# Cross-attention on one core: values of two batches projected inside the attention units

### Which function is being tuned?

```
q, kv   = layer_norm(x) , layer_norm(context)        # x, context: (4, 512, 256) fp32
qh      = heads(LN_q(x) @ w_q.T)                      # 16 heads of 16
kh, vh  = heads(LN_k(context) @ w_k.T), heads(LN_v(context) @ w_v.T)
attn    = softmax(qh @ kh.T / 4)                      # 512 x 512 for each batch and head
out     = x + concat(attn @ vh) @ w_fc.T + b_fc
```

### What was edited?

The values of batches two and three are projected in units 1 to 4, one piece in each (`LATE_VALUES`), into the bank of the output tiles; what they read is kept in a buffer of its own, `late_ctx`, and `ones` shares the memory of `f_sb`. Units 1 to 4 and 8 to 13 now share one order, `unit_with_more`, with new tables of banks and groups (five reductions of two banks in place of two in units 8 to 13, and in place of four in units 1 to 4). In unit 0 the first value product comes five tiles earlier. The outputs of units 13 and 14 are transposed by VectorE straight from PSUM, and ScalarE no longer copies them out. `warm_up` and the start of unit 0 no longer wait for values.

```diff
@@ tables of the third kind of unit
-              (5, 4, 0, 5, 1, 6, 3, 4, 6, 3, 1, 4, 6, 5, 1, 2))
+              (0, 2, 6, 4, 5, 6, 0, 6, 2, 6, 2, 5, 4, 5, 0, 1))
...
-             ((0, 2), (2, 1), (3, 2), (5, 1), (6, 1), (7, 1), (8, 1), (9, 1), (10, 1), (11, 1), (12, 1), (13, 1), (14, 1), (15, 1)))
-ROWS_BANK = (4, 6, 0)
-ROWS_AT = (8, 9, 5, 8)
+             ((0, 2), (2, 1), (3, 1), (4, 2), (6, 1), (7, 1), (8, 1), (9, 2), (11, 2), (13, 2), (15, 1)))
+ROWS_BANK = (4, 6, 5)
+ROWS_AT = (8, 9, 9, 8)
 FIRST_OUT = 8
+LATE_VALUES = 4
-FC_BANK = 5
+FC_BANK = 3
-LAST_BANK = (1, 4, 5, 6)
+LAST_BANK = (0, 1, 4, 6)
...
-        "SSMMSMMSMSTMSFSMMSMSMSSSSMMMSMSMMS")
+        "MMSSMSMSMMSSFSMMSSMMMTMSSSMMMMSSSS")
...
 def of_unit(u):
-    return min(u, 1) + (u >= FIRST_OUT)
+    return 0 if u == 0 else 2 if u <= LATE_VALUES or u >= FIRST_OUT else 1
@@ GpSimd
             minus_max_parts(0, 0, first=True)
-            pool.wait_ge(s_vev, 2 * (B - 1))
+            pool.wait_ge(s_vev, 2)
...
                     minus_max_parts(b, g)
+                    if g == 0:
+                        pool.wait_ge(s_vev, 2 * (b + 1))
                     stage_values(b, g)
@@ ScalarE
-                    nc.scalar.activation(lnT[:, n, f, :], bank[BANK["xcc"[n], b, f]], ACT.Identity,
+                    dst = late_ctx[:, b - 2, f, :] if n == 2 and b >= 2 else lnT[:, n, f, :]
+                    nc.scalar.activation(dst, bank[BANK["xcc"[n], b, f]], ACT.Identity,
...
             def unit_output(u):
                 act.wait_ge(s_pv, T * (u + 1))
-                if u >= UNITS * LAST + 2:
-                    act.wait_ge(s_turn, u - UNITS * LAST - 1)
-                elif u >= 2:
+                if u >= 2:
...
-            values(B - 1, 0)
-            values(B - 1, 1)
...
-                if FIRST_OUT <= u < WOVEN and m % TILES == 8:
-                    woven_output(u - FIRST_OUT)
-                if u and m % TILES == (5 if u < FIRST_OUT else 5 if u < WOVEN else 3):
+                if of_unit(u) == 2 and u < WOVEN and m % TILES == 6:
+                    woven_output(u - FIRST_OUT) if u >= FIRST_OUT else values(2 + (u - 1) // 2, (u - 1) % 2)
+                if 0 < u < WOVEN and m % TILES == 5:
                     unit_output(u - 1)
@@ VectorE
-                if u < UNITS * B - 1:
+                if u == UNITS * LAST:
                     dve.wait_ge(s_oev, u + 1)
                     nc.vector.transpose(turned[:, n, :], o_sb[:, n, :]).then_inc(s_turn, 1)
                 else:
@@ TensorE
                 if t == 0:
                     pe.wait_ge(s_vst, u + 1)
-                    if u:
+                    if u > UNITS * LAST + 1:
+                        pe.wait_ge(s_turn, u - UNITS * LAST)
+                    elif u:
                         pe.wait_ge(s_oev, u)
...
             def warm_up():
-                pe.wait_ge(s_vev, 2 * B)
+                pe.wait_ge(s_rest, 4 * B)
...
                 max_transpose(u + 1, mt_ps[rows_bank(u + 1)])
+                values_product(0)
                 maximum(5)
...
                 maximum(8)
-                values_product(0)
                 maximum(9)
...
-            def unit_with_output(u):
+            def unit_with_more(u):
...
-                output_tile(u - FIRST_OUT)
+                values(2 + (u - 1) // 2, (u - 1) % 2) if u < FIRST_OUT else output_tile(u - FIRST_OUT)
                 score(6)
...
             max_two(5)
-            values(2, 0)
             max_two(6)
             transposes(3, 0)
-            values(2, 1)
             max_two(7)
...
             max_two(13)
-            values(3, 0)
             max_two(14)
-            values(3, 1)
             max_two(15)
...
-            pe.wait_ge(s_vev, 2 * B - 1)
             first_unit()
-            for u in range(1, FIRST_OUT):
-                unit(u)
-            for u in range(FIRST_OUT, WOVEN):
-                unit_with_output(u)
+            for u in range(1, WOVEN):
+                unit_with_more(u) if of_unit(u) == 2 else unit(u)
```

More of the change, by code:

```diff
@@ L44 @@
               (2, 6, 3, 2, 6, 0, 6, 0, 5, 1, 5, 6, 4, 2, 5, 6),
-              (5, 4, 0, 5, 1, 6, 3, 4, 6, 3, 1, 4, 6, 5, 1, 2))
+              (0, 2, 6, 4, 5, 6, 0, 6, 2, 6, 2, 5, 4, 5, 0, 1))
 MAX_BANK = ((5, 1, 0, 6, 5, 0, 1, 2, 5, 0, 1, 2, 6, 5, 1, 4),
             (5, 0, 1, 4, 5, 2, 1, 4, 3, 2, 0, 3, 1, 0, 3, 4),
-            (1, 2, 6, 3, 4, 2, 0, 1, 2, 0, 5, 2, 0, 4, 6, 3))
+            (5, 4, 3, 0, 1, 2, 4, 5, 1, 3, 4, 0, 1, 2, 3, 6))
 MAX_PLACE = ((0, 8, 1, 9, 2, 3, 10, 11, 12, 4, 13, 5, 14, 6, 15, 7),
@@ L50 @@
              (0, 8, 9, 1, 2, 4, 3, 11, 10, 5, 12, 13, 14, 6, 7, 15),
-             (0, 8, 9, 1, 10, 2, 11, 3, 12, 4, 13, 5, 6, 14, 15, 7))
+             (8, 0, 9, 1, 2, 10, 11, 3, 12, 4, 13, 5, 6, 7, 14, 15))
 MAX_GROUP = (((0, 1), (1, 2), (3, 2), (5, 2), (7, 1), (8, 1), (9, 2), (11, 1), (12, 2), (14, 1), (15, 1)),
              ((0, 1), (1, 2), (3, 1), (4, 1), (5, 2), (7, 2), (9, 1), (10, 1), (11, 1), (12, 2), (14, 1), (15, 1)),
-             ((0, 2), (2, 1), (3, 2), (5, 1), (6, 1), (7, 1), (8, 1), (9, 1), (10, 1), (11, 1), (12, 1), (13, 1), (14, 1), (15, 1)))
@@ L55 @@
-ROWS_BANK = (4, 6, 0)
-ROWS_AT = (8, 9, 5, 8)
+             ((0, 2), (2, 1), (3, 1), (4, 2), (6, 1), (7, 1), (8, 1), (9, 2), (11, 2), (13, 2), (15, 1)))
+ROWS_BANK = (4, 6, 5)
+ROWS_AT = (8, 9, 9, 8)
 FIRST_OUT = 8
+LATE_VALUES = 4
 WOVEN_OUTS = WOVEN - FIRST_OUT
-FC_BANK = 5
+FC_BANK = 3
 AFTER = {WOVEN * T: WOVEN_OUTS, WOVEN * T + 4: WOVEN_OUTS + 1, WOVEN * T + 6: WOVEN_OUTS + 2}
-LAST_BANK = (1, 4, 5, 6)
+LAST_BANK = (0, 1, 4, 6)
 OUT_BANK = (2, 3)
-TAIL_BANK = (1, 4, 0, 5, 6, 2, 3)
+TAIL_BANK = (0, 1, 5, 4, 6, 2, 3)
@@ L64 @@
 UNIT = ("SSSMSSSMMMSMSTMMSMSSMMMSSSMMMSMMS",
         "MMSSSMSMSMSMMMMSSSTMSMSSSMMMSSSMM",
-        "SSMMSMMSMSTMSFSMMSMSMSSSSMMMSMSMMS")
+        "MMSSMSMSMMSSFSMMSSMMMTMSSSMMMMSSSS")
 FIRST = [("x", 0), ("q", 0), ("c", 0), ("k", 0), ("v", 0), ("x", 1), ("c", 1), ("q", 1)]
 LATER = [("k", 1, 0), ("k", 1, 1), ("v", 1, 0), ("x", 2, 0), ("x", 2, 1), ("v", 1, 1), ("c", 2, 0), ("c", 2, 1),
-         ("q", 2, 0), ("q", 2, 1), ("k", 2, 0), ("k", 2, 1), ("v", 2, 0), ("x", 3, 0), ("x", 3, 1), ("v", 2, 1),
-         ("c", 3, 0), ("c", 3, 1), ("q", 3, 0), ("q", 3, 1), ("max", 0, 0), ("k", 3, 0), ("k", 3, 1), ("v", 3, 0),
-         ("v", 3, 1)]
+         ("q", 2, 0), ("q", 2, 1), ("k", 2, 0), ("k", 2, 1), ("x", 3, 0), ("x", 3, 1),
+         ("c", 3, 0), ("c", 3, 1), ("q", 3, 0), ("q", 3, 1), ("max", 0, 0), ("k", 3, 0), ("k", 3, 1)]
@@ L141, in turns @@
             else:
-                order.append(("out", u - FIRST_OUT))
+                order.append(("out", u - FIRST_OUT) if u >= FIRST_OUT else ("value", u - 1))
     for m in range(WOVEN * TILES, ALL):
@@ L153, in bank_of @@
     kind, n = slot
-    return {"score": score_bank, "max": max_bank, "rows": rows_bank, "out": out_bank}[kind](n)
+    return {"score": score_bank, "max": max_bank, "rows": rows_bank, "out": out_bank, "value": lambda v: FC_BANK}[kind](n)
 TURNS = turns()
@@ L188, in build @@
         heat = sb("heat", [P, S], BF16)
-        ones = sb("ones", [2 * MROWS, S])
         xin = sb("xin", [P, B * T, DM])
@@ L213, in build @@
         f_sb = sb("f_sb", [P, 2, DM])
+        ones = f_sb[0:2 * MROWS].rearrange("p a c -> p (a c)")
+        late_ctx = sb("late_ctx", [P, 2, FT, S])
         heads_out = cin[:, :, :].rearrange("p a b -> p (a b)").rearrange("p (h t) -> p h t", h=2)
@@ L265, in wait_bank @@
                 eng.wait_ge(s_mtev, n + 1)
+            elif kind == "value":
+                eng.wait_ge(s_vev, 2 * 2 + n + 1)
             elif n < WOVEN_OUTS:
@@ L505, in _ @@
                 stage_values(0, g, first=True)
-            pool.wait_ge(s_vev, 2 * B)
             for b in range(1, B - 1):
@@ L518, in _ @@
                 minus_max_parts(B - 1, g)
+                if g == 0:
+                    pool.wait_ge(s_vev, 2 * B)
                 stage_values(B - 1, g)
@@ L552, in values @@
                 nc.scalar.activation(v_all[:, bass.ds(b * T + 2 * k, 2)],
-                                     bank[BANK["v", b, k]].rearrange("p (t n) -> p t n", t=2), ACT.Identity)\
+                                     bank[BANK["v", b, k] if b < 2 else FC_BANK].rearrange("p (t n) -> p t n", t=2),
+                                     ACT.Identity)\
                   .then_inc(s_vev, 1)
@@ L569, in _ @@
                 first_parts(i, (2, 3))
-                values(i, 0)
+                if i < 2:
+                    values(i, 0)
                 transposed(i + 1, 0)
-                values(i, 1)
+                if i < 2:
+                    values(i, 1)
                 transposed(i + 1, 1)
@@ L776, in _ @@
             scale_unit(UNITS * LAST)
+            scale_unit(UNITS * LAST + 1)
             add_input(WOVEN_OUTS)
-            scale_unit(UNITS * LAST + 1)
+            scale_unit(UNITS * LAST + 2)
             add_input(WOVEN_OUTS + 1)
-            scale_unit(UNITS * LAST + 2)
```

(36 more changed lines are left out.)

### What does the profiler show before the change?

One profiled execution on the slowest core, in us unless ns is written; L12 is line 12 of the kernel. 1 busy time (PEld: TensorE's weight loads), 2 busy tenths in 40 slices (PEclk: granted clock), 3 DMA queues, 4 the chain that ended last, 5 costly groups with the idle time before them and its releaser, 6 DMA issues.

```text
span 248.0 us, 4181 instructions
## 1 busy us (share of the span) xinstructions
PE 240.4 (97%) x1318; PEld 108.8 (44%) x1319; DVE 206.2 (83%) x363; ACT 180.0 (73%) x353; POOL 49.9 (20%) x111
## 2 busy tenths in 40 slices
PE   8799999999999999999999999999999999999985
PEld 2348474463543343444343443434434343433444
DVE  4899798997767799999999999899998999981243
ACT  2275757257275698898988988888897898989730
POOL 2000000011020202014221424612437132053000
PEclk9999999999995899999999999999999999999999
DMA  6958799483570327344262545723527341113104
GB/s 184 337 142 319 212 292 345 161 268 122 203 183 5 99 77 193 100 141 139 63 182 68 149 134 149 192 77 125 146 81 192 113 149 27 36 61 131 44 0 169
DMA packets 26219, 36.02 MB, mean 145 GB/s; under 512 B 4390, under 2 KB 12838, under 8 KB 26198
## 3 DMA queue, kind: packets, MB, share of 16 engines
q1 hardware_dynamic: 26198, 35.77, 47.8%
HBM read 21.53 MB, written 13.73 MB: 142 GB/s over the span
## 4 chain that ended last, share of the span: by engine, by line
PE 77%; DVE 9%; DMA 6%; SPq 4%; ACT 2%; issue 1%; ACTq 0%; DVEq 0%
PE ps L876 26%; PE ps L836 20%; PE ps L863 17%; PE ps L893 5%; PE ps L806 3%; DMA q_rows<-parts 3%; SPq L322 3%; PE ps L815 2%; DVE xn L657 2%; DVE parts L665 1%; PE ps L896 1%; DMA xin<-x 1%; DVE neg_max L673 1%; DVE stats L629 1%; DMA k_rows<-parts 1%
## 5 line engine op out<-in xcount | busy, mean ns | idle before, releaser
L611 ACT ACTIVATE probs<-ps 128x512 f32<-128x512 f32 x256 | 134.7, 602 | 23.8 <-PE ps L863 21.7
L687 DVE TENSOR_REDUCE neg_max<-ps 128x1 f32<-128x512 f32 (+1 forms) x179 | 135.6, 818 | 11.5 <-PE ps L836 10.1
L836 PE MATMUL ps<-ks,qs 48*128 48x512 f32 x256 | 79.3, 456 | 0.3 <-DVE neg_max L673 0.2
L863 PE MATMUL ps<-qs,ks 51*128 51x512 f32 x256 | 76.7, 444 | 0.7 <-ACT v_all L552 0.3
L876 PE MATMUL ps<-probs,v_st 128*32 128x512 f32 x512 | 69.9, 618 | 1.1 <-ACT probs L611 0.9
L836 PEld LDWEIGHTS ps<-ks,qs 48*128 48x128 f32 x256 | 35.3, 187 | 45.7 <-issue 14.0
L863 PEld LDWEIGHTS ps<-qs,ks 51*128 51x128 f32 x256 | 36.9, 187 | 25.8 <-ACT probs L611 12.0
L461 POOL TENSOR_TENSOR m_parts<-neg_max,zeros 128x16 bf16<-128x16 f32 x16 | 3.6, 223 | 165.5 <-DVE neg_max L687 90.4
L673 DVE TENSOR_REDUCE neg_max<-ps 128x2 f32<-128x1024 f32 x16 | 19.3, 1219 | 4.7 <-PE ps L836 4.7
L538 ACT ACTIVATE lnT<-ps,lnc 128x512 f32<-128x512 f32 x24 | 16.9, 775 | 6.9 <-PE ps L796 6.9
L876 PEld LDWEIGHTS ps<-probs,v_st 128*32 128x32 f32 x512 | 10.3, 108 | 24.0 <-issue 19.6
(11 more groups left out here) (55 smaller groups left out, 146.3 us busy)
## 6 DMA issues: line engine op xcount, KB each, us to landing
q_rows<-parts SPq DMA_DIRECT2D x8, 512.0 KB, 3.3
k_rows<-parts SPq DMA_DIRECT2D x8, 512.0 KB, 3.0
qs<-q_rows SPq DMA_DIRECT2D x32, 128.0 KB, 2.7
ks<-k_rows SPq DMA_DIRECT2D x32, 128.0 KB, 3.0
unit_out<-o_sb SPq DMA_DIRECT2D x12, 256.0 KB, 2.3
cin<-context SPq DMA_DIRECT2D x4, 512.0 KB, 7.1
qs<-q_rows SPq DMA_DIRECT2D x32, 64.0 KB, 2.6
ks<-k_rows SPq DMA_DIRECT2D x32, 64.0 KB, 2.9
```

The costliest lines, as they stand in the source:

```text
L611: nc.scalar.activation(probs[:, q % 4, m % G, :], bank[score_bank(m)], ACT.Exp, scale=SCALE)\
L687: nc.vector.tensor_reduce(dst, src, AX.X, ALU.max, negate=True).then_inc(s_red, 1)
L836: r = nc.tensor.matmul(bank[max_bank(n)], qs[own, g, c, bass.ts(t, P)], ks[own, g, c, :], start=True, stop=True)
L863: nc.tensor.matmul(bank[score_bank(m)], ks[own, g, j // 2, bass.ts(t, P)], qs[own, g, j // 2, :], start=True, stop=True).then_inc(s_st, 1)
```

### How long did it take before?

| what | before |
|---|---|
| median of 3 runs | 248.21 us (247.07 to 248.22) |
| profiled execution, its own time / its span | 249.77 us / 248.0 us |
| TensorE busy | 240.4 us, 97% of the span |
| VectorE busy | 206.2 us, 83% |
| ScalarE busy | 180.0 us, 73% |
| GpSimd busy | 49.9 us, 20% |
| a reduction of maxima, one bank / two banks | 683 ns / 1219 ns |
| matmuls of the values, all eight pieces | 15.6 us busy |

### Faster or slower?

The kernel now needs 4.3% more time.

The changed kernel took 259.48 us (median of four runs, 256.51 to 260.96) against 248.15 us: 1.0431 times the time before, 95% interval 1.0362 to 1.0499. The forecast was 249.5 us in a range up to 252.0; the time lies far above it.

What follows compares the result with a forecast made beforehand. It took TensorE as full in units 1 to 4, with VectorE also holding the head's end: 248.2 - 1.3 + 5.0 - 0.9 + 0.0 - 0.8 - 0.5 = 249.7 us. It predicted 249.5 us, range 245.8 to 252.0.

Steps and rivals of the forecast that it cites:

- A unit with a piece at 11.3 us, +5.0 us for four: Units 1 to 4: TensorE already full, so each piece of values adds 1.25 us to a plain unit of 10.06 us.
- an order can absorb part of a piece: Units 1 to 4: a unit's order of work absorbs about 0.6 of an output tile's 1.06 us of TensorE.
- The head -1.3 us: Head's end: without batch three's pieces VectorE's gaps close, about 1.6 us for VectorE and 1.1 us for the first score.
- The pieces of batch two: Head: they stood where VectorE had unbroken work, so moving them gives back about nothing.
- I count zero: Clock in the first unit, mean 0.69: lighter head's end against early value product, net 0.0 us, uncertainty 2 us.
- Units 8 to 13 -0.9 us: Six units with outputs: VectorE, busy 9.87 of 10.44 us, gets lighter in the new order and may give 0.15 each.
- The tail -0.8 us: Tail: two copies of 0.63 us leave ScalarE, which shares the pace of the quads there with TensorE.
- The earlier first product -0.5 us: Unit 0: the first value product placed earlier saves perhaps 0.5 us.

Runs made afterwards that it cites:

- the second trace: The changed kernel run again with no edit, on one chip with the next kernel: 258.39 us, 1.0379 of the time before; the traced execution took 258.90 us.

### Why was the prediction wrong, and what the time went into?

The change moved four pieces of the value projection, about 2 us of TensorE each, out of the head (the part before the sixteen attention units) into units 1 to 4. The forecast was 249.5 us; 259.48 us was measured, 1.043 times the time before. In a trace of the changed kernel that took 258.90 us, the span is 9.1 us longer than before: 5.5 us in units 1 to 4, 3.0 us up to the end of unit 0, and 0.6 us in unit 13.

The main cause is the move itself, in two parts. First, the four units went from 40.22 to 45.71 us in the traces (+5.5 us), since TensorE was busy for 10.02 of their 10.06 us and had no room. With the pieces back in the head and all else of the change kept, the four took 42.21 us and the kernel 250.11 us, 2.6 us above the kernel before beside it: 2.0 us of that are the new order of these units without a piece, and the pieces add 3.5 us to it. With the pieces in the units in their old order, behind the fifth score, the four took 46.85 us.

Second, the emptied TensorE lost its clock in every run of the changed kernel, and that took more than the head gave back. In the head the clock fell to 0.50 (1.2 GHz) at 50.3 us, behind a wait of 1.23 us for VectorE and 0.3 us into one of 2.61 us, where before it had stayed at 1.00; it fell again at 70.8 us, behind waits of 1.09 and 1.32 us. Matmuls without any use in the four empty places, run in the changed kernel, brought the clock to 1.00 and the time to 254.25 us, against 259.48 and, measured again, 258.39 us. These were not all on one chip (1.0284 of the time before, against 1.0431 and 1.0379, each beside its own runs of before). But on the chip of the 258.39 us a kernel with such matmuls, and with the pieces in the old order of the units, took 254.25 us at a clock of 1.00, although units 1 to 4 took 1.1 us more in it.

Step by step:

- A unit with a piece at 11.3 us, +5.0 us for four: near; 11.38 to 11.53 us, +5.5 us. That an order can absorb part of a piece holds as well: in the old order a piece cost 1.65 us, in the new one 0.87 us, but the new order without a piece is itself 0.45 us a unit longer than the old.
- The head -1.3 us: missing in the sum. The pieces of batch two gave back nothing, as was said, because VectorE was unbroken there. The end can come 2.2 us sooner than before: with useless matmuls in the places of batch two alone, the first score came at 67.28 us for 69.45. In the changed kernel the first low clock took that away, and it came at 69.30 us.
- "I count zero" for the clock, with an uncertainty of 2 us: this is the step that failed most. It looked only at the stretch that was already low, in unit 0, and not at the gap that the prediction's own reading made. If VectorE runs unbroken while TensorE loses 4 us of work, TensorE must idle there. Useless matmuls in the gaps saved 4 to 5 us in the medians (2.4 to 3.6 us by the ratios to before), and 2.5 and 4.9 us at the end of unit 0 in two traces, although they also took back the 2.0 us by which the head could have been shorter. Each gap called a stretch of its own: with only the places of batch two filled, unit 0 began 2.0 us sooner than with all filled, its clock fell at 68.2 us, where with all filled it did not fall, and it ended 0.4 us later.
- Units 8 to 13 -0.9 us through fewer, double reductions: not there. VectorE's busy time over units 8 to 12 fell from 49.6 to 48.9 us, about what was counted on, but they took 52.79 and 52.80 us, and unit 13 took 0.63 us more, for a cause that stays open. VectorE, busy for 9.87 of the 10.44 us of unit 8 before, was not their limit; TensorE was busy for all of both stretches.
- The tail -0.8 us by two copies fewer on ScalarE: not there. Unit 14 took 9.21 us in both, ScalarE's busy time in it going from 9.01 to 8.13 us. TensorE was busy for all of it.
- The earlier first product -0.5 us: no run took it alone, so it stays open.

The terms added up to 249.7 us and the forecast was 249.5 us; nothing was said for the difference.

The Trainium skill, "TensorE: Matmul & The Clock Gate", section "HAM oscillation — how this bites in real kernels", tells of a kernel whose TensorE waits for data and then starts each tile of work at half rate, and advises to arrange the work so that TensorE stays at full rate. By that rule the trace agrees in part: the transposes behind the 2.61 us wait took 1.97 us for 1.09. But the clock had fallen 0.3 us into that wait, and in the second trace it fell at 48.8 us, before the wait of 1.78 us that followed, so the longest wait had not yet passed when it fell.

The range was too narrow on the side of slower: its upper bound allowed 2 us for the clock, and nothing for an end at which every expected gain is missing at once (0.9, 0.8 and 1.3 us).

### What carries over to other kernels?

Work moved off an engine gives back only what that engine's work, and no other's, was holding up; before moving it, ask which engine will set the pace of the place it leaves, and what the first engine does meanwhile. If TensorE will wait there for another, count low clock as a price: here each of two gaps brought a stretch of 6.8 us or more at half clock, which cost 2.0 and 2.4 us where it was shortest. And an engine at 94% busy, or even 98%, is not yet the limit of a stretch in which another is at 100%: making it lighter brought nothing, neither with VectorE in units 8 to 12 nor with ScalarE in unit 14.

### What did the runs show of the hardware?

- The clock fell to 0.50 behind waits of 1.2 us (at 50.3 us in one trace of the changed kernel, at 48.8 us in the other), and behind waits of 1.09 and 1.32 us. It also fell in the kernel before at 75.0 us, where no wait of TensorE's matmuls since 69 us was over 0.35 us and TensorE was busy for 5.63 of the 6 us ahead of it; what called that one is not shown. Once low it stayed so for 6.8, 10.2 or 13.7 us.
- How often it falls varies between runs of one kernel: the kernel before ran with a mean clock of 0.986 to 1.00, the changed one with 0.953 to 0.973, and its times ranged from 256.51 to 260.07 us. With nine bf16 matmuls of 512 columns in each of the four empty places the clock was 0.999 or 1.00 and the times lay within 0.8 us, though the kernel's own matmuls are nearly all fp32.
- A weight load that waits 1.2 us for a DMA may cost the matmuls 0.3 us, since it waits beside the matmul that is running.
